# Order of key fetches and of the search's extra transfers on one DMA queue, in a fused attention and expert block

## What was changed

Two edits of SyncE's program; the transfers are the same ones. The constant rows of ones and the first two heads' keys of the first attention are issued ahead of the second batch's parts, where before they stood behind the parts of units 8 and 12. And in each of the heads 2 to 13 of the first attention, SyncE waits until that head's gather is complete before it issues the extra key and query terms.

```diff
                         if h == 2:
                             parts_landed(1)
                         k = (h - 2) % 6
                         if h < 14:
+                            sp.wait_ge(gathered, h + 3)
                             key_term(1, (h - 2) // 6 * DH, (h - 2) // 6, k)
                             query_term(1, (h - 2) // 6 * DH, (h - 2) // 6, k)
                 else:
...
             for g in range(3):
                 queries_to_sbuf(0, g)
+            key_ones(0)
+            for par in range(2):
+                first_keys(0, par)
             for u in range(NU):
                 parts_to_dram(1, u)
                 if u == share(G + 1)[-1]:
                     queries_to_sbuf(0, 3)
-                if u == 8:
-                    key_ones(0)
-                if u == 12:
-                    for par in range(2):
-                        first_keys(0, par)
             attention_keys(0)
```

## What the kernel has to compute

```python
scores = jnp.einsum('bhqd,bhkd->bhqk', q, k) * scale
sparsity = scores.max(axis=-1) - scores.mean(axis=-1)
_, top_idx = jax.lax.top_k(sparsity, U)              # U = 307 of 2048 queries
q_sel = jnp.take_along_axis(q, top_idx[..., None], axis=2)
scores_sel = jnp.einsum('bhud,bhkd->bhuk', q_sel, k) * scale
attn = jax.nn.softmax(scores_sel, axis=-1)
out_sel = jnp.einsum('bhuk,bhkd->bhud', attn, v)
out = jnp.zeros_like(q).at[bi, hi, top_idx].set(out_sel)
```

## Where the time went without the edit

| | us |
|---|---|
| median of 3 runs | 1648.62 |
| lowest and highest | 1648.59, 1650.77 |
| the profiled execution's own time | 1640.96 |
| its span in the profile | 1638.9 |
| TensorE matmul busy | 1501.4 (92%) |
| VectorE busy | 1218.9 (74%) |
| ScalarE busy | 1041.9 (64%) |
| GpSimd busy | 267.0 (16%) |

### Its profile

The page is one execution under the profiler, slowest core; times in us unless marked ns, Lnnn a source line. Parts: engine busy times, 40 slices in busy tenths (PEclk is TensorE's granted clock), DMA queues, the critical chain, the costliest instruction groups (busy, mean ns, idle before and its releaser), DMA issues.

```text
span 1638.9 us, 28513 instructions
## 1 busy us (share of the span) xinstructions
PE 1501.4 (92%) x8674; PEld 837.0 (51%) x8674; DVE 1218.9 (74%) x2910; ACT 1041.9 (64%) x1404; POOL 267.0 (16%) x317
## 2 busy tenths in 40 slices
PE   7989999998779999999998989989999999989999
PEld 3532222223345532222222745544788986479988
DVE  6689999999866759999999887856756443675511
ACT  4588888887546678888887547763343473333464
POOL 2430000004413362000000213341111000111100
PEclk9999999999989999999999999999999999999999
DMA  5751111131522201111112211120134302014410
GB/s 187 245 154 39 51 45 39 39 97 39 165 63 68 64 19 39 50 47 39 39 40 89 67 32 50 53 64 24 39 123 162 102 29 77 0 33 156 163 48 32
DMA packets 93457, 119.38 MB, mean 73 GB/s; under 512 B 22862, under 2 KB 78766, under 8 KB 92860
## 3 DMA queue, kind: packets, MB, share of 16 engines
q1 hardware_dynamic: 90300, 117.66, 23.5%
q0 software_dynamic: 3072, 0.66, 0.4%
HBM read 93.46 MB, written 24.79 MB: 72 GB/s over the span
## 4 chain that ended last, share of the span: by engine, by line
PE 46%; DVE 33%; issue 13%; DMA 3%; ACT 3%; POOL 1%; SPq 0%; DVEq 0%; ACTq 0%; POOLq 0%
DVE work_area L1239 25%; PE psum L2045 7%; PE psum L2109 6%; PE psum L1890 5%; PE psum L1913 5%; PE psum L1988 4%; PE psum L1904 4%; PE psum L2056 3%; DVE big_area L1239 2%; PE psum L2065 2%; DMA work_area<-heads_out 2%; PE psum L2099 2%; PE psum L1746 1%; PE psum L1721 1%; ACT big_area L919 1%
## 5 line engine op out<-in xcount | busy, mean ns | idle before, releaser
L1239 DVE CUSTOM_DVE_ANT_0 work_area<-psum,work_area 128x1024 f32<-128x1024 f32 x512 | 589.3, 1220 | 9.5 <-PE psum L1782 5.5
L849 ACT ACTIVATE work_area<-psum 128x1024 f32<-128x1024 f32 x512 | 510.4, 1026 | 78.1 <-DVE big_area L1239 29.1
L1782 PE MATMUL psum<-work_area 96*128 96x512 bf16 x1024 | 310.7, 385 | 48.1 <-DVE big_area L1239 7.5
L1772 PE MATMUL psum<-work_area 96*128 96x512 bf16 x1024 | 306.0, 381 | 7.7 <-ACT work_area L849 2.3
L1782 PEld LDWEIGHTS psum<-work_area 96*128 96x128 bf16 x1024 | 63.8, 97 | 266.9 <-DVE big_area L1239 250.8
L867 ACT ACTIVATE work_area<-psum 128x614 f32<-128x614 f32 x192 | 124.0, 681 | 87.7 <-PE psum L1904 87.5
L1772 PEld LDWEIGHTS psum<-work_area 96*128 96x128 bf16 x1024 | 89.1, 98 | 153.3 <-ACT work_area L849 58.6
L703 POOL DMA_INDIRECT heads_out<-work_area x96 | 98.0, 1021 | 190.9 <-DVE work_area L1394 169.8
L1988 PE MATMUL psum<-slots_T,work_area 128*128 128x512 f32 x256 | 117.5, 603 | 0.0
L2045 PE MATMUL psum<-work_area,xn 128*128 128x128 f32 x1024 | 117.2, 275 | 0.0
L2109 PE MATMUL psum<-expert_out,work_area 128*128 128x256 f32 x512 | 115.6, 379 | 1.1 <-ACT work_area L984 1.1
(11 more groups left out here) (255 smaller groups left out, 2046.4 us busy)
## 6 DMA issues: line engine op xcount, KB each, us to landing
work_area<-in_L_ffn_w_dram SPq DMA_DIRECT2D x32, 1024.0 KB, 5.5
work_area<-k_parts SPq DMA_DIRECT2D x192, 64.2 KB, 2.1
work_area<-q_parts SPq DMA_DIRECT2D x192, 64.0 KB, 2.2
k_parts<-work_area SPq DMA_DIRECT2D x24, 384.0 KB, 4.0
q_parts<-work_area SPq DMA_DIRECT2D x16, 384.0 KB, 2.5
big_area<-q_parts SPq DMA_DIRECT2D x16, 384.0 KB, 5.3
work_area<-k_parts SPq DMA_DIRECT2D x32, 192.0 KB
x_res<-in_L_attn_x_dram SPq DMA_DIRECT2D x8, 512.0 KB, 6.7
```

The costliest lines, as they stand in the source:

```text
L849: s.activation(SC[:, t % 4], PS[:, 2 * (n % 2):2 * (n % 2) + 2].rearrange("p a n -> p (a n)"), ACT.Relu).then_inc(relu_done, 1)
L1239: v.tensor_tensor_reduce(SC[:, t % 4], PS[:, 4 + 2 * (t % 2):6 + 2 * (t % 2)].rearrange("p a n -> p (a n)"), SC[:, t % 4], 1.0, -3.0e38, A ...
L1772: last = mm(PS[:, 2 * (n % 2) + k], QS1[par][0:TERMS, t * P:(t + 1) * P], KS[par][0:TERMS, k * 512:(k + 1) * 512], start=True, stop=True)
L1782: last = mm(PS[:, 4 + 2 * (t % 2) + k], QS1[par][0:TERMS, t * P:(t + 1) * P], KS[par][0:TERMS, K1 + k * 512:K1 + (k + 1) * 512], start=Tru ...
```

## Forecast, written ahead of the run

The prediction took TensorE, around the change, to wait for other engines and for keys' landing. Minus 2.4 and minus 3.5 us sum to minus 5.9, cut to minus 5.5, giving 1643.1 us, range 1639.5 to 1647.5.

## On the chip

Change in run time: -0.26%.

| | before | after |
|---|---|---|
| median, timed side by side (20 runs each), us | 1650.55 | 1646.91 |
| lowest and highest | 1646.44, 1654.7 | 1643.2, 1650.37 |
| ratio, 95% interval | | 0.9974, 0.9965 to 0.9983 |
| profiled execution, us (span) | 1640.96 (1638.9) | 1646.47 (1644.4) |

By the ratio the kernel is faster by 0.26%, or 4.3 us of 1650.55; the two medians themselves lie 3.6 us apart. The two profiled executions stand the other way round: that of the kernel before took 1640.96 us, less than any of its 20 timed runs.

A forecast was written before the change was run, and what follows sets the result against it.

The forecast's parts named there:

- The early keys: End of the first search: keys fetched at its start let the second batch's parts land in time, minus 2.4 us.
- charge nothing for the parts at the start of the search: Search start: first parts may land late, but their slots are needed some 8 us after issue; no cost.
- The hold of the extra transfers: First attention: extras held until the gather completes start when keys have mostly landed, shortening waits at score matmuls, minus 3.5 us.
- The strongest way to the other side: Mid-head extras lie just ahead of the next keys; twelve heads wait about 0.8 us each, 1656 us; slower 0.07.
- The sum: Whole kernel: both gains together minus 5.9 us, cut to minus 5.5 for small losses, giving 1643.1 us.
- The first term: The gain from keys fetched at the first search's start, minus 2.4 us on the path.
- The second: The gain in the first attention from holding the extra transfers until the gather is complete, minus 3.5 us.
- the allowance for small losses: Whole kernel: the cut of the summed gain from minus 5.9 to minus 5.5 us.

## Looking back

### Why the kernel became faster, and where the prediction was right and wrong

The main cause that the runs show is the early fetch of the first two heads' keys. Before, the six fetches stood in the queue ahead of the second batch's last parts; ScalarE then waited 4.66 us (4.71 in a second trace) for a slot that a transfer of those parts had to free, and the chain through VectorE's last subtraction, the one-hot and the mean key held back the first gather. Issued at the start of the search, the keys meet no parts, and the first gather starts at 452.86 us in place of 455.30 and 455.35. That wait of ScalarE stands in all six traces of kernels that fetch these keys late, with 4.50 to 5.21 us, and in neither of the two that fetch them early. With this edit alone the gather starts at 452.74 us and the kernel takes 0.9982 of its time (interval 0.9968 to 0.9996), about 2.9 us less, where both edits together gave 4.3.

- **The early keys, forecast 2.4 us: right in mechanism, and in size as far as the runs tell.** ScalarE's wait went, VectorE's two waits of 2.04 and 0.35 us went, and the first gather moved up by 2.5 us. That all that stands behind would shift with it was too simple: with the early keys alone the third head waited 3.21 us for its scores in place of 1.81, and of the 2.6 us won at the first gather only 1.4 remained there. The measured 2.9 us have an interval from 0.7 to 5.3. It was also right to charge nothing for the parts at the start of the search: no unit there waits for a transfer.
- **The hold of the extra transfers, forecast 3.5 us: the basis was wrong.** The step that failed was to add up 15.6 us of waits before the heads' scores in one trace, to take half of them as the extras' price, and half of that as the gain. That execution (1640.96 us) was shorter than every timed run, and its waits were not typical. In a second trace of the same kernel they were 5.9 us, in the trace after, with the hold, 5.5. The reason is the heads' length. Where a head needs only 7.9 us, the keys of the next are often not there in time (in the first trace, keys issued at 504.08 us were used at 513.51, after a wait of 0.28). In the five other traces of kernels with no added transfers the heads from the fourth to the fourteenth mostly took 9.0 to 9.2 us, and nearly always the keys were there in time. The extras do delay the keys: by the landing records that the traces keep, the keys of the fifth to fourteenth heads landed on average 9.6 and 9.7 us after their issue began where extras follow directly (early keys alone, second trace of before), 8.8 and 8.9 where they are held, and 9.0 with none beside them. These 0.7 us or so for each head are hidden in heads of 9.1 us. With six extra transfers for each head in place of two, not held, the heads varied from 8.3 to 10.8 us.
- **What the hold is worth: a few us at most, and not traced to one place.** Alone it took 0.998 of the time (0.9965 to 0.9996), which is 3.3 us by that ratio and 1.9 us by the medians. So by time alone the two edits can't be ranked, and 0.9974 for both against 0.9982 for the early keys is within the intervals. What it could win is the wait of the third head, whose keys are issued late behind the last parts. That wait was 3.21 us with the early keys alone and 1.94 us with both edits; but it was also 1.81 us in the second trace of before, and 1.68 us with no extras beside the heads, so single traces do not settle it. In the trace of the hold alone there was no such wait, but there TensorE ran at half its clock for longer before that head (a granted clock of 0.80 from 464 to 476 us, against 1.00), and the head began 2.2 us later. Clearest is the pair of runs that tripled the extra transfers, both with a slow clock there (0.84 and 0.83): the third head waited 2.06 us without the hold and not at all with it. In the trace with both edits the third head was shorter than in the second trace of before, by the clock. The stretch from 476 to 488 us, in the second trace of before and then after, shows the granted clock as the number behind POOL's count:
```profile
476.00:488.00 12.00, 10.35 (x78) 5.34 (x82) 6.23 (x31) 5.71 (x10) 3.29 (x3) 0.86 0.20 54
```
```profile
476.00:488.00 12.00, 12.00 (x107) 6.63 (x106) 8.89 (x43) 7.85 (x13) 4.91 (x5) 1.00 0.20 60
```
  Before, TensorE was granted half its clock (1.2 of 2.4 GHz) for a part of this stretch, after a wait of 1.81 us; after, with a wait of 1.94 us, it was not. The fourth head then starts as these rows say:
```profile
487.16 0.69 PE L1904 MATMUL psum<-work_area 99*128 99x307 bf16 x4
```
```profile
483.70 0.69 PE L1903 MATMUL psum<-work_area 99*128 99x307 bf16 x4
```
  That is 3.46 us sooner: 2.49 us from the first gather (455.35 to 452.86), and about 1 us more by the fourth head. The granted clock of this stretch is 0.86 in all five traces of kernels without the hold and 1.00 in all three with it; but one of the five had no extras beside the heads at all, so that it is the hold's doing stays open.
- **The strongest way to the other side, held transfers just ahead of the next head's keys: not seen at this size, but real.** With three times as many extra transfers the hold made the kernel slower, 1.0145 against 1.003 without it, mostly because SyncE issued the next keys late, behind the held transfers. At two transfers for each head the keys behind them are still in time.
- **The sum.** Forecast were 5.5 us less than 1648.6, that is 1643.1; measured were 4.3 less by the ratio, and 1646.9 beside a kernel before that took 1650.55 in the same runs. The first term was sized about right. The second was put at 3.1 after the allowance for small losses; the whole less the first term is 1.9 us. That it came out of this order is luck, since it was worked out from waits of an untypical trace.

Two rules of the Trainium skill bear on this. "DMA: Bandwidth & Descriptors", section "Issuing engines are not separate DMA queues", says that transfers started by ScalarE, SyncE or GpSimd run on the same 16 DMA engines and interleave. The traces agree for one issuing engine: with 24 transfers of 64 KB issued right behind the last head's keys, that head's scores waited 8.88 us, though the keys had been issued first.

"Perfetto Trace Analysis", section "Tensor Engine Instruction (MATMUL, LD_WEIGHTS)", says that the profiler's end of a matmul is an estimate and that the semaphore is sent when PSUM has acknowledged the bytes. The traces agree that the two can part: scores that by their rows ended at 537.73 us (537.04 and 0.69) let the exponentials begin only at 539.21.

### What to carry to other kernels

A transfer that nobody needs soon belongs in a stretch where the queue is idle, not ahead of one whose landing frees a slot; look for the engine that waits on a landing, and then at what was issued just before it. Before small waits of one trace are added up to a gain, set the profiled execution's own time beside the timed runs: where it lies outside them, take a second trace of the same kernel. A hold until an event protects what was issued before it and burdens what is issued after it, since an issuer that works in order issues that later too; how far the event lies from the next urgent transfer decides which weighs more. A delay of a transfer costs nothing while the stage that uses it is long enough to hide it.

### What the runs showed of the hardware

The same kernel has heads of 7.9 us in one execution, where they do not wait for keys, and of about 9.17 us in another. In the longer ones the fifth exponential of a head begins 1.5 to 1.8 us after its scores' modelled end, from the fourth to the fourteenth head of the first attention, in all five other traces without added transfers, with and without either edit; in the trace with heads of 7.9 us it begins within 0.1 us. With three times the extras, not held, it was 0.8 to 1.7 us in all but one of these heads; held, it stood in every other head. The last two heads, for which VectorE no longer builds one-hots, hardly show it. What holds back these scores' semaphore was not found.
